# One kernel, one change: splitting the sorted positions once for two chunks of eight columns

### What does this kernel compute?

```python
x = _layernorm(x + _L0_gnn_ref(x, W_t, W_u, b_u, src, dst))      # mean of x[src] per dst, two products, relu
x = _layernorm(x + _L1_gnn_ref(x, eps, edge_index))              # degree-normed sum of x[src] per dst
x = _layernorm(x + _L2_gnn_ref(x, w, w, src, dst, ...))          # weighted sum of x[dst] per src, two products
x = _layernorm(x + _L3_gnn_ref(x, edge_attr, ..., src, dst))     # mish(x[src] + edge_attr @ W_e + b), summed, two products
```

### What does the change do?

The split into tile and lane is no longer done for each chunk but once for two chunks. Chunk c's two reductions write one half of a 16-wide `posi`; only behind those of an odd chunk do the four small operations follow, over 16 columns. An even chunk's position unit now has the two reductions alone, and its halves of `tile_f` and `lane_h` come one chunk later. `tile_f` and `lane_h` have two buffers of 16 columns where they had three of 8; `posi`, `tile8` and `lane8` have one of 16. The reductions of an even chunk wait for the casts of the pair before; they waited for the masks of chunk c - 3.

```diff
-            posi = sb("posi", [P, 3, 8], i32)
+            posi = sb("posi", [P, 16], i32)
-            lane8, tile8 = sb("lane8", [P, 3, 8], i32), sb("tile8", [P, 3, 8], i32)
-            lane_h, tile_f = sb("lane_h", [P, 3, 8], f16), sb("tile_f", [P, 3, 8])
+            lane8, tile8 = sb("lane8", [P, 16], i32), sb("tile8", [P, 16], i32)
+            lane_h, tile_f = sb("lane_h", [P, 2, 16], f16), sb("tile_f", [P, 2, 16])
...
-                        h = c % 3
+                        h = c // 2 % 2
                         if POS_AT[c] == i:
                             for g in (2 * c, 2 * c + 1):
                                 red[g] = v(lambda: e.tensor_reduce(
-                                    posi[:, h, 4 * (g % 2):4 * (g % 2) + 4],
+                                    posi[:, 4 * (g % 4):4 * (g % 4) + 4],
                                     group_ps(g).rearrange("p (b c) -> p c b", c=4), AX.X, ALU.max), rank[g],
-                                    *([made[c - 3]] if c >= 3 else []), chain=False)
+                                    *([lane_at[c - 1]] if c >= 2 and c % 2 == 0 else []), chain=False)
                                 yield OP
-                            v(lambda: e.tensor_scalar(tile8[:, h, :], posi[:, h, :], 7, 127, ALU.logical_shift_right, ALU.bitwise_and))
-                            v(lambda: e.tensor_scalar(lane8[:, h, :], posi[:, h, :], 127, None, ALU.bitwise_and), chain=False)
-                            yield OP
-                            v(lambda: e.tensor_copy(tile_f[:, h, :], tile8[:, h, :]))
-                            lane_at[c] = v(lambda: e.tensor_copy(lane_h[:, h, :], lane8[:, h, :]), chain=False)
-                            yield OP
+                            if c % 2:
+                                v(lambda: e.tensor_scalar(tile8[:, :], posi[:, :], 7, 127, ALU.logical_shift_right, ALU.bitwise_and))
+                                v(lambda: e.tensor_scalar(lane8[:, :], posi[:, :], 127, None, ALU.bitwise_and), chain=False)
+                                yield OP
+                                v(lambda: e.tensor_copy(tile_f[:, h, :], tile8[:, :]))
+                                lane_at[c] = lane_at[c - 1] = v(lambda: e.tensor_copy(lane_h[:, h, :], lane8[:, :]), chain=False)
+                                yield OP
...
-                        h, r = c % 3, c % 3
+                        h, r, k0 = c // 2 % 2, c % 3, c % 2 * 8
...
-                                lane_h[:, h, :].rearrange("p (a b) -> p a b", a=1).to_broadcast([P, P, 8]), ALU.is_equal), chain=False)
+                                lane_h[:, h, k0:k0 + 8].rearrange("p (a b) -> p a b", a=1).to_broadcast([P, P, 8]), ALU.is_equal), chain=False)
```

More of the change, by code:

```diff
@@ L1417, in one_column @@
                             def one_column(k):
-                                return lambda: e.tensor_scalar(oneh[:, r, k, :], iota128b[:, :], tile_f[:, h, k:k + 1], None, ALU.is_equal)
+                                return lambda: e.tensor_scalar(oneh[:, r, k, :], iota128b[:, :], tile_f[:, h, k0 + k:k0 + k + 1], None, ALU.is_equal)
                             def scaled_column(k, w, pf):
-                                return lambda: e.tensor_scalar(oht[:, r, k, w * P:(w + 1) * P], iota128b[:, :], tile_f[:, h, k:k + 1],
+                                return lambda: e.tensor_scalar(oht[:, r, k, w * P:(w + 1) * P], iota128b[:, :], tile_f[:, h, k0 + k:k0 + k + 1],
                                                                pf[:, 8 * c + k:8 * c + k + 1], ALU.is_equal, ALU.mult)
```

### What does the profiler show before the change?

The page is one execution under the profiler, slowest core; times in us unless marked ns, Lnnn a source line. Parts: engine busy times, 40 slices in busy tenths (PEclk is TensorE's granted clock), DMA queues, the critical chain, the costliest instruction groups (busy, mean ns, idle before and its releaser), DMA issues. The chain is left out here.

```text
span 8676.1 us, 152623 instructions
## 1 busy us (share of the span) xinstructions
PE 6154.5 (71%) x41439; PEld 5245.9 (60%) x41440; DVE 5357.4 (62%) x11130; ACT 3744.6 (43%) x7969; POOL 6056.2 (70%) x6364
## 2 busy tenths in 40 slices
PE   5788888888879999999534444444446777777776
PEld 2566666667769888898433333333345666666665
DVE  8899898898877888777722222222225555555554
ACT  4445345351052222222422222222236777777775
POOL 3577777777567666767377777777767777777774
PEclk7899999998899999999766666666668888888888
DMA  2111111111142111212322222222223333333332
GB/s 65 40 51 50 51 51 50 51 51 48 36 137 55 53 51 52 54 52 53 83 58 60 64 60 64 60 64 60 64 70 105 109 110 108 109 109 109 109 110 68
DMA packets 573569, 607.53 MB, mean 70 GB/s; under 512 B 111964, under 2 KB 470108, under 8 KB 572828
## 3 DMA queue, kind: packets, MB, share of 16 engines
q0 software_dynamic: 198720, 407.38, 18.0%
q1 hardware_dynamic: 297386, 152.17, 6.1%
q10 hardware_dynamic: 76722, 38.13, 1.5%
HBM read 558.72 MB, written 38.51 MB: 69 GB/s over the span
## 5 line engine op out<-in xcount | busy, mean ns | idle before, releaser
L2206 PE MATMUL ps<-M,oh 128*128 x7056 | 1283.6, 349 | 1068.7 <-ACT M L2568 1037.5
L2070 POOL DMA_INDIRECT M<-t,ixb x1664 | 1630.1, 980 | 503.9 <-issue 495.5
L2023 POOL DMA_INDIRECT M<-in_x,ixb x1573 | 1565.4, 995 | 590.7 <-issue 575.5
L2206 PEld LDWEIGHTS ps<-M,oh 128*128 128x128 f32 x7056 | 1193.9, 253 | 1243.4 <-issue 1182.0
L2070 POOL DMA_INDIRECT M<-x,ixb x1664 | 1578.1, 948 | 503.9 <-issue 503.1
L2023 POOL DMA_INDIRECT M_any<-t,ixb x1309 | 1240.1, 947 | 517.9 <-issue 462.0
L1442 ACT ACTIVATE oht<-oneh,ot 128x128 f16<-128x128 f16 x3200 | 948.7, 387 | 1017.0 <-DVE oneh L1418 1016.3
L2224 DVE TENSOR_TENSOR acc<-acc,ps 128x1024 f32 x294 | 358.0, 1218 | 1586.0 <-PE ps L1782 1586.0
L1960 DVE TENSOR_TENSOR acc<-acc,ps 128x774 f32 (+1 forms) x988 | 943.0, 954 | 553.2 <-PE ps L1782 537.2
L2568 ACT ACTIVATE M<-M,wD 128x128 f32<-128x128 f32 x1664 | 517.2, 388 | 1490.1 <-DMA M<-x,ixb 1474.6
L1930 PE MATMUL ps<-M_any,oh 128*128 x5928 | 1040.5, 295 | 39.9 <-issue 33.1
(11 more groups left out here) (319 smaller groups left out, 9179.5 us busy)
## 6 DMA issues: line engine op xcount, KB each, us to landing
er<-in_edge_attr SPq DMA_DIRECT2D x414, 256.0 KB
M<-x,ixb POOLq DMA_INDIRECT x1664
M<-t,ixb POOLq DMA_INDIRECT x1664
M<-in_x,ixb POOLq DMA_INDIRECT x1573
M_any<-t,ixb POOLq DMA_INDIRECT x1309
x<-lay SPq DMA_DIRECT2D x48, 256.0 KB, 2.4
part<-x ACTq DMA_DIRECT2D x48, 256.0 KB
lay<-in_x SPq DMA_DIRECT2D x24, 256.0 KB, 4.5
```

The costliest lines, as they stand in the source:

```text
L2023: e.indirect_dma_start(M1[:, m1_slot(s, t), :] if layer else M[:, t % RING, 0:P], None, table[0:rows, :], bass.IndirectOffsetOnAxis(ap=ixb ...
L2070: e.indirect_dma_start(M2[:, t % RING, :], None, table[:, :], bass.IndirectOffsetOnAxis(ap=ixb[:, t:t + 1], axis=0)).then_inc(s_g[n % 16], 16)
L2206: ins = e.matmul(ps_flat[:, bass.ds(slot * P, P)], oh[:, j, :], tile_at(M2, tile, P), start=False, stop=False)
```

### How long did it take before?

| | us |
|---|---|
| median of 3 runs | 8668.71 |
| lowest, highest | 8665.7, 8677.11 |
| the profiled execution, its time | 8677.9 |
| its span, first to last instruction | 8676.1 |
| layer 0 without the two sorts ahead of it, from | 241 |
| DVE busy over the span | 5357.4 |
| PE busy over the span | 6154.5 |
| POOL busy over the span | 6056.2 |

### What did the forecast say?

DVE was taken to pace the sort's units, PE the rest of each period. Periods 32.5 us plus the first two sorts 5.8 gave 38 us off the 8668.7 median: 8630.7 us, range 8612 to 8655.

### Did it help?

The kernel now needs 0.78% less time.

The changed kernel took 8607.2 us (median of 4 runs, 8601.8 to 8618.7); the kernel before took 8672.9 us beside it (4 runs, 8665.7 to 8686.0). The ratio is 0.9922, with a 95% interval of 0.991 to 0.9935: 66 us less, between 56 and 78. The profiled execution took 8618.7 us, 59.2 us less than that of before. Forecast were 38 us, with 8612 as the lower end of the range. The direction was right; the size was not.

The account below looks back on a forecast made before the run.

Parts of the forecast that it names:

- Rival 1: PE takes over, first in unit 14; half the periods' saving becomes waits, 22 us left, 8647 us; chance 0.17.
- rival 2: POOL's gathers pace the periods, so only the sorts that run alone gain: 5.8 us, 8663 us; chance 0.10.
- rival 4: Slower: `lane_h` read as a slice makes wide compare L1434 lose its rate; 81 us slower, 8750 us; chance 0.03.
- 8 x 0.44 = 3.5 us a sort in the periods: DVE, 11 periods: each of eight removed groups of four small operations saves 0.44 us, read from instruction starts.
- width and waits, and what is paid back: DVE: 16-wide operations cost 0.3 us a sort, first masks of chunks 4 and 14 waiting for casts another 0.3.
- the two lone sorts: First two sorts, running alone until 241 us: 2 x (3.5 - 0.3 - 0.3) = 5.8 us saved, at 0.50 us a group.
- the place behind chunk 6: Lone sorts, units without a mask between: the reduction already waits 0.32 us for PE's rank matmuls, so this group's saving counted lost.
- Rival 3: Removed DVE operations give back their whole durations: 71 us saved, 8598 us; chance 0.05.
- chunk 4's wait: DVE: chunk 4's first mask now follows the cast it waits for, costing 0.13 us.
- One statement on POOL: POOL's two stops for free slots, 5.6 us in the period read, shrink by 3 us, not all.

Follow-up runs that it names:

- the two bases: Kernel before and changed kernel, each with one more value-preserving register operation per group of 12 steps on TensorE and per table entry on SyncE: 8722.4 and 8659.3 us.

### Why was the prediction wrong?

The bound was read rightly. DVE sets the pace in the sort's units, its waits for PE stayed (155.6 and 156.7 us), PE did not take over in unit 14 (3.15 to 2.69 us, the full 0.46), though it did ahead of unit 8's addition in three of the 11 periods; layers 1 to 3 only moved. (Six even chunks, 2.6 us, fall in the 70 us of the earlier trace rows, not five; it changes nothing.) Rival 1 and rival 2 fall by that, rival 4 by L1435's 682 ns.

The step that failed is the term "8 x 0.44 = 3.5 us a sort in the periods", and in it the sentence that without the group the next instruction starts where the first of the four did. In unit 7 the next instruction was not waiting in the queue: a register load, which the prediction does not have at all, stood ahead of it, and its start hung on the group's waits. I took two groups, those of chunks 5 and 6, for all eight. From the start of `tile` to the next instruction with data, the mean over 11 periods is 1.39 us in unit 7, 0.52 in units 11 and 21, and 0.43 to 0.47 in units 9, 14, 16, 19 and 23. The same terms with what they measured:

| term | forecast | profiles |
|---|---|---|
| unit 7 beyond 0.44 | 0 | 9.1 us (0.83 x 11) |
| the other seven groups | 33.9 us (7 x 0.44 x 11) | 38.6 us (3.51 x 11) |
| chunk 0's group itself | 4.8 us | 4.8 us |
| width and waits, and what is paid back | -6.2 us | -5.4 us |
| the two lone sorts | 5.8 us | 9.3 us |
| degree periods, rest | 0 | 2.8 us |
| sum | 38 us | 59.2 us |

Two thirds of the miss, then, are the load that the group kept open and the groups that cost more than the two I looked at; unit 11's group costs 0.52 us in the mean because one of its instructions is stretched at times (below). The seven groups' own means sum to 3.26 us, and what the seven units lost beyond that, 0.25 us a period, is not explained. In the lone sorts a chunk gave 0.55 us and not 0.50 (between the two bases each lone sort is 4.4 us shorter, 8 x 0.55, with width and waits already taken off), and the place behind chunk 6, whose saving I had given up to PE, gave most of it. How these 3.5 us divide over waits and starts was not settled: taking the changed waits alone gave nothing. The 6.5 us between the profiles' 59.2 and the medians' 65.7 lie within what the interval leaves open.

Rival 3's time, 8598 us, lies nearer to the measured one than the forecast's 8631, and the rival is wrong all the same. Units 14, 16, 19 and 23 lost 0.44 to 0.47 us, not the 0.67 of four whole durations. By the copies that the Trainium skill reports (VectorE: DVE Perf Modes, section "The DRAIN you can't avoid"), which take the same time with a semaphore behind each, chunk 4's wait would also be free; it cost 0.2 us here. That section's remark that an instruction which isn't held starts earlier agrees with `lane`, 0.12 us behind `tile` at 1244.86 while `tile` takes 0.20.

One statement on POOL was right in direction and short in consequence. The excess of gather intervals over 1.25 us, where it is more than 0.05, sums to 10.9 us in a period before and 6.4 after (all periods but the first): POOL's stops shrank by what the period did. In the changed kernel the period of the earlier trace rows shows this as its only stop over 0.6 us:

```profile
1278.35 0.95 POOL L2024 DMA_INDIRECT M<-in_x,ixb  x1 [0.85 <-DMA M<-in_x,ixb]
```

What ended this stop is an earlier gather's landing; the same stands in three more periods, while in four others a stop of 2.9 to 3.0 us by "issue" is left. 121 gathers at 1.25 us are 151 of the period's 157.8. The gathers are now near, which may be why more sharing gave little; that wasn't tried apart.

### What carries over to other kernels?

To price an instruction that goes, look at each place where it stands, not at one: the mean of a unit over all periods, cut at an instruction that every unit has, finds the odd one at once; where the lengths of a unit alternate, take the mean of each kind. Rows of busy time don't show register loads on a queue; a small "issue" ahead of an instruction that needs loaded registers was such a load here, and what hid it was work for which the queue didn't wait. A total that fits a rival proves nothing until the places fit too.

### What did the runs show of the hardware?

- The load of four block registers takes two times, in turn from period to period. Over layers 0 and 1 of the kernel before, the 126 loads of even periods took 338 to 370 ns and the 108 of odd ones 958 to 974, whatever unit they stand in; the 26 loads of two registers at the periods' ends took 520 to 540 ns in both. The table's row is read from entry 38 s + u on, 4 bytes each, with u a multiple of four; that is a multiple of 16 bytes for even s and 8 off one for odd s, if the row itself starts at one. The turn of lengths is measured, its cause by alignment is not.
- Of the mask instructions L1418 behind 600 us in the kernel before, 149 took more than 0.33 us, and each of these started 0.4 to 0.7 us behind the start of one of POOL's indirect DMAs. Of the 881 that took 0.26 us or less one started between 0.5 and 0.7 us behind one. The changed kernel shows the same, with 169 in that window. So at one point of a gather's 1.25 us a DVE instruction of this kind takes up to some 0.2 us longer, and where the stretched one is waited for, as `lane` by `tile_f`, the queue loses it. No experiment took the gathers away, so the mechanism is open.
- One register operation more for a group of 12 steps on TensorE, with its like on SyncE, came with 0.3% more time (8722.4 against 8693.0 us); which of the two costs it was not tried.
